# A sandwich of two expert layers and a chunked linear attention: a gate spread over four steps, a tanh in place of exp, a new order of work, and another head for the expert loops

**Profiler page.** One profiled execution on the slowest core, in us unless ns is written; L12 is line 12 of the kernel. 1 busy time (PEld: TensorE's weight loads), 2 busy tenths in 40 slices (PEclk: granted clock), 3 DMA queues, 4 the chain that ended last, 5 costly groups with the idle time before them and its releaser, 6 DMA issues. The chain is left out here.

```text
span 1469.7 us, 47209 instructions
## 1 busy us (share of the span) xinstructions
PE 1285.6 (87%) x17036; PEld 1169.3 (80%) x17036; DVE 1091.2 (74%) x2888; ACT 911.6 (62%) x1866; POOL 889.6 (61%) x1579
## 2 busy tenths in 40 slices
PE   7758996996669999999999999999999737996997
PEld 7758996996558888887888888888887627996996
DVE  7985672674768888989988899899887464762674
ACT  4516662772457777777777777777676325762773
POOL 3763672566365656676675776776757451673567
PEclk9979998998789999999999999999999758998999
DMA  8648866682012212232222232322222277876682
GB/s 245 214 132 252 295 225 235 221 276 75 18 26 44 49 42 58 54 76 73 65 74 69 66 73 58 76 68 67 68 63 58 86 214 220 270 241 216 232 284 87
DMA packets 218577, 193.41 MB, mean 132 GB/s; under 512 B 105188, under 2 KB 182250, under 8 KB 218352
## 3 DMA queue, kind: packets, MB, share of 16 engines
q1 hardware_dynamic: 184800, 114.06, 28.7%
q0 software_dynamic: 24576, 67.94, 12.7%
q10 hardware_dynamic: 8976, 8.40, 2.0%
HBM read 102.63 MB, written 94.01 MB: 134 GB/s over the span
## 5 line engine op out<-in xcount | busy, mean ns | idle before, releaser
L1727 DVE SCALAR_TENSOR_TENSOR raw_w<-attn_raw,taps,raw_w 128x256 f32<-128x256 f32 x576 | 241.7, 482 | 4.7 <-ACT raw_w L2133 4.6
L518 PE MATMUL ffn_both<-ws,ffn_xhi 128*128 x1152 | 204.8, 291 | 0.6
L518 PEld LDWEIGHTS ffn_both<-ws,ffn_xhi 128*128 128x128 f32 x1152 | 165.5, 193 | 3.4 <-issue 3.2
L2411 POOL TENSOR_TENSOR attn_inv<-attn_inv,attn_term 64x14 f32<-64x14 f32 (+6 forms) x448 | 137.6, 307 | 35.1
L1327 PE MATMUL attn_fr<-attn_xhi,wqkv 128*128 128x256 f32 x768 | 140.1, 292 | 3.6 <-ACT attn_bth L2140 2.0
L2408 POOL TENSOR_TENSOR attn_term<-attn_small,attn_inv 64x14 f32<-64x14 f32 (+6 forms) x448 | 122.8, 274 | 32.6
L541 PE MATMUL ffn_yb<-ws,ffn_hhi 128*128 x576 | 120.3, 292 | 6.5 <-DVE ffn_hlo L747 6.2
L2450 POOL TENSOR_TENSOR attn_factors<-attn_squared,attn_powers 128x10 f32<-128x10 f32 x28 | 55.1, 1969 | 111.1 <-DVE attn_squared L1825 111.1
L518 PE MATMUL ffn_both<-ws,ffn_xlo 128*128 x576 | 117.6, 286 | 0.0
L742 DVE TENSOR_TENSOR ffn_hid<-ffn_both,ffn_sil 128x512 f32<-128x512 f32 x72 | 49.8, 691 | 90.2 <-ACT ffn_sil L864 90.2
L1327 PEld LDWEIGHTS attn_fr<-attn_xhi,wqkv 128*128 128x128 f32 x768 | 110.4, 193 | 7.0 <-ACT attn_bth L2140 2.7
(11 more groups left out here) (340 smaller groups left out, 3837.7 us busy)
## 6 DMA issues: line engine op xcount, KB each, us to landing
ffn_xb<-second_rows SPq DMA_DIRECT2D x48, 259.0 KB
ffn_more_rows<-second_rows SPq DMA_DIRECT2D x48, 259.0 KB, 3.9
raw_w<-second_rows SPq DMA_DIRECT2D x40, 259.0 KB
ffn_more_rows<-first_rows SPq DMA_DIRECT2D x64, 131.0 KB, 2.5
attn_xin<-x_after_first ACTq DMA_DIRECT2D x32, 256.0 KB, 2.9
attn_xres<-x_after_first SPq DMA_DIRECT2D x32, 256.0 KB
x_after_attention<-attn_xres SPq DMA_DIRECT2D x32, 256.0 KB, 2.2
attn_xg<-x_after_attention SPq DMA_DIRECT2D x32, 256.0 KB, 3.6
```

The costliest lines, as they stand in the source:

```text
L518: last = pe.matmul(hp[:, j, :], (xhi, xlo)[b][:, k % 2, q, j * P:(j + 1) * P], ws[:, bass.ds(experts[j], 1), a, q].rearrange("p o d -> p ( ...
L1727: dve.scalar_tensor_tensor(acc[:, j, r], raw[:, j, r, :, tap:tap + P], taps[:, j, r, tap:tap + 1], acc[:, j, r], ALU.mult, ALU.add)\
L2411: pool.tensor_tensor(v[:, j + 1:, 0:j], v[:, j + 1:, 0:j], term[:, 0:k, 0:j], ALU.subtract)\
```

**Timings so far.**

| what | value |
|---|---|
| time before, median of 3 runs | 1471.06 us (1468.05 to 1474.2) |
| the profiled execution's own time | 1471.4 us |
| its span | 1469.7 us |
| PE (TensorE matmul) busy | 1285.6 us, 87% |
| DVE (VectorE) busy | 1091.2 us, 74% |
| ACT (ScalarE) busy | 911.6 us, 62% |
| POOL (GpSimd) busy | 889.6 us, 61% |
| mean granted TensorE clock | 0.945 |
| PE busy from 480 to 1040 us (attention) | 539.4 of 560 us |
| DVE busy from 480 to 1040 us | 498.6 of 560 us |
| PE busy from 50 to 100 us (first gate) | 31.7 of 50 us |
| DVE busy from 50 to 100 us | 42.0 of 50 us |
| PE busy from 1180 to 1220 us (between attention and second expert loop) | 13.0 of 40 us |

**Computes.**

```python
x = L0_attn_x                                     # (2, 4096, 256)
x = x + 0.5 * ffn(layernorm(x), gate_w, w1, w2, w3)
x = x + attn(layernorm(x), Wq, Wk, Wv, Wb, conv_q_w, conv_k_w, conv_v_w, rms_w, Wo)
x = x + 0.5 * ffn(layernorm(x), gate_w, w1, w2, w3)

def ffn(x):                                       # 8 experts, 2 per token
    scores = softmax(x @ gate_w)
    top_scores, top_idx = top_k(scores, 2)
    scale = zeros.at[tokens, top_idx].set(top_scores)
    xs = scale.T[:, :, None] * x[None]
    h = silu(xs @ w1) * (xs @ w3)                 # per expert, hidden 128
    return (h @ w2).sum(over experts)

def attn(x):                                      # 4 heads of 64, chunks of 64 tokens
    q, k, v = (silu(dwconv4(x @ W)) for W in (Wq, Wk, Wv)); q, k normalized; beta = sigmoid(x @ Wb)
    per chunk: A = I + tril(K*beta @ K.T, -1); T = inverse(A); W = T @ (K*beta); U = T @ (V*beta)
        mid = U - W @ S.T; O = Q @ S.T + (tril(Q @ K.T)) @ mid; S = S + mid.T @ K
    return rmsnorm(O) * rms_w @ Wo
```

**Change tried.** In the first layer's gate the three VectorE additions of the prefix over the tiles (`upto2`, `upto4`, `upto8`) are gone: TensorE adds them up with eight more matmuls of ones over shifted views. The row statistics of a later group are split in two halves, the first half ahead of `places`. In the attention the second layer's gate keeps its additions; its work, which lay in steps 1, 2 and 3 of four, now lies in steps 1, 2, 3 and 0, the softmax's Exp becomes a Tanh of half the argument on ScalarE with three more VectorE operations (exp(x) = (1 + t) / (1 - t)), and the order of calls in every engine's `body` is another one, that of the DMA queue too. In the expert loops the head of each of the two halves of a layer is another: VectorE makes the low part of the first step before it scales the next, it scales the third step in place of ScalarE, the first `up` comes ahead of `turn_rows` of the second step, which stands in its middle, and six matmuls that nothing reads stand before it.

```diff
-    pe.matmul(pos[:, 0:2 * GB * E], before[:], choice.rearrange("p r j e -> p r (j e)"),
-              start=True, stop=False, skip_group_check=True)
-    pe.matmul(pos[:, 0:2 * GB * E], ones[:],
-              upto8[:, :, GB - 1:2 * GB - 1].rearrange("p r j e -> p r (j e)"),
-              start=False, stop=True, skip_group_check=True)
-    pe.matmul(pos[:, 2 * GB * E:2 * (GB + 1) * E], ones[:], upto8[:, :, 2 * GB - 1, :],
-              start=False, stop=True, skip_group_check=True).then_inc(pos_done, 1)
+    pe.matmul(ranks_of[:, :, 0:GB], before[:], choice[:], start=True, stop=False, skip_group_check=True)
+    for later in range(1, GB + 1):
+        last = pe.matmul(ranks_of[:, :, later:], ones[:], choice[:, :, 0:GB + 1 - later],
+                         start=False, stop=(later == GB), skip_group_check=True)
+    last.then_inc(pos_done, 1)
...
 
 def turn_rows(k):
-    if k in (1, NSP + 1):
-        pe.wait_ge(xs_second, 1 if k == 1 else 2)
+    if k in (1, 2, NSP + 1, NSP + 2):
...
@@ -507,12 +502,17 @@
             last = pe.transpose(tr[:, q, j * P:(j + 1) * P], xs[:, k % 2, j, q * P:(q + 1) * P], ident[:])
     last.then_inc(tr_done, 1)
 
-def up(k, experts):
+def up(k, experts, head):
+    wait(pe, sil_ready, k)
+    wait(pe, hid_ready, k)
+    if head:
+        for _ in range(6):
+            pe.matmul(hp[:, 0, 0:P], ident[:], ident[:], start=True, stop=True, skip_group_check=True)
     pe.wait_ge(xhi_ready, k + 1)
     pe.wait_ge(xlo_ready, k + 1)
-    wait(pe, sil_ready, k)
-    wait(pe, hid_ready, k)
     for j in range(TPB):
+        if head and j == TPB // 2:
+            turn_rows(k + 1)
         for t, (a, b) in enumerate(TERMS):
...
@@ -569,11 +569,10 @@
 for start, end in HALVES:
     keep_busy(start)
     turn_rows(start)
-    turn_rows(start + 1)
     of = None
     for k in range(start, end):
         now = table_row(k, 0, mybir.EngineType.PE, E - 1)
-        up(k, now)
+        up(k, now, k == start)
         if k + 2 < end:
             turn_rows(k + 2)
...
 
         @block.vector
         def _(dve):
-def ln_stats(m):
+def ln_stats(m, h):
     wait(dve, stats_ready, m)
     wait(dve, row_made, 2 * (m - 3))
-    for j in range(GB):
-        if j % TPB == 0:
-            wait_x(dve, m, j // TPB)
+    wait_x(dve, m, h)
...
     dve.wait_ge(pick, n + 9)
     dve.tensor_reduce(rank2[:], ranked[:], AX.X, ALU.max).then_inc(pick, 1)
     dve.wait_ge(pick, n + 10)
-    dve.tensor_tensor(choice[:, 1], ranked[:], over(rank2[:]), ALU.is_equal).then_inc(pick, 1)
-    dve.wait_ge(pick, n + 11)
-    dve.tensor_tensor(upto2[:, :, GB:], choice, picked[:, :, GB - 1:2 * GB - 1], ALU.add).then_inc(pick, 1)
-    dve.wait_ge(pick, n + 12)
-    dve.tensor_tensor(upto4[:, :, GB:], upto2[:, :, GB:], upto2[:, :, GB - 2:2 * GB - 2], ALU.add)\
-       .then_inc(pick, 1)
-    dve.wait_ge(pick, n + 13)
-    dve.tensor_tensor(upto8[:, :, GB:], upto4[:, :, GB:], upto4[:, :, GB - 4:2 * GB - 4], ALU.add)\
-       .then_inc(mask_ready, 1)
+    dve.tensor_tensor(choice[:, 1], ranked[:], over(rank2[:]), ALU.is_equal).then_inc(mask_ready, 1)
 
 def scores(m):
...
         dve.tensor_tensor(lo, raw, hi.bitcast(F32), ALU.subtract).then_inc(attn_lo, 1)
 
 if first_stage:
-    for buf in (picked, upto2, upto4, upto8):
-        dve.memset(buf[:, :, 0:GB], 0.0).then_inc(cleared, 1)
     table.zeros(dve, cleared)
     for m in range(2):
-        ln_stats(m)
-    dve.wait_ge(cleared, 8)
+        for h in range(2):
+            ln_stats(m, h)
+    dve.wait_ge(cleared, 4)
     dve.wait_ge(consts, CONSTS)
     column_sums_out()
     rstds(0)
@@ -783,19 +773,22 @@
         row_ends(m)
         if m + 1 < NG:
             rstds(m + 1)
+        if m + 2 < NG:
+            ln_stats(m + 2, 0)
         places(m)
         if m + 2 < NG:
-            ln_stats(m + 2)
+            ln_stats(m + 2, 1)
     dve.wait_ge(row_part, ROWS * NG)
     table.work_out(dve, nextrow[:, NG % 2], tab, past, skipped, tab_step, tab_ready)
     for e in range(E):
         split_low(e)
 
 for start, end in HALVES:
-    second_scaled(start + 1)
     goals(start)
     low_part(start)
+    vector_scaled(start + 1)
     goals(start + 1)
+    vector_scaled(start + 2)
     low_part(start + 1)
     for k in range(start, end):
...
 for start, end in HALVES:
     scaled(start)
     high_part(start)
-    scaled(start + 2)
     high_part(start + 1)
     for k in range(start, end):
...
 
 def load_rows(v):
     n, c = v
-    if n < LAST - 1:
-        load_step(n, (c - 1) % 4)
-    if n == LAST - 1 and c in (1, 2):
-        for i in range(c - 1, 4 if c == 2 else 1):
-            load_step(n, i)
-    if n == LAST and c == 3:
+    if c == 1 and 0 < n < LAST:
+        load_step(n - 1, 3)
+    if n < LAST - 1 and c != 1:
+        load_step(n, (c - 2) % 4)
+    if (n, c) in ((LAST - 1, 2), (LAST, 3)):
         for i in range(4):
             load_step(n, i)
...
 def body(f, g, t, s, u, v):
     if g:
         spread_blocks(g)
+    if s:
+        if s[0] == NS - 1:
+            load_weights()
+    if g:
         take_blocks(g)
-    if v:
-        load_rows(v)
     if s:
         load_residual(s)
-        if s[0] == NS - 1:
-            load_weights()
         store_result(s)
     if g:
         collect_inverses(g)
         place_inverses(g)
+    if v:
+        load_rows(v)
 
...
         gate_turn(u)
     if t:
         second_products32(t)
+    if t and isinstance(t[0], int) and (t[0] == 0):
+        column_sums()
     if s:
         out_turn(s)
-    if t and isinstance(t[0], int) and (t[0] == 0):
-        column_sums()
     if u:
         gate_products(u, v)
     if t:
         first_products64(t)
-    if v and v[1] == 3 and v[0] != LAST - 1:
-        positions(v, u)
     if s:
         out_project(s)
     if t:
         second_products64(t)
     if f:
         turn_back(f)
+    if v and v[1] == 3 and (v[0] != LAST - 1):
+        positions(v, u)
 
...
 def gate_scores(v):
     n = v[0]
     dve.wait_ge(gexp_ready, n + 1)
+    dve.tensor_scalar(lexp[:], ltanh[:], -1.0, 1.0, ALU.mult, ALU.add).then_inc(gscl_part, 1)
+    dve.wait_ge(gscl_part, 5 * n + 1)
+    dve.reciprocal(lexp[:], lexp[:]).then_inc(gscl_part, 1)
+    dve.wait_ge(gscl_part, 5 * n + 2)
+    dve.scalar_tensor_tensor(lexp[:], ltanh[:], 1.0, lexp[:], ALU.add, ALU.mult).then_inc(gscl_part, 1)
+    dve.wait_ge(gscl_part, 5 * n + 3)
     dve.tensor_reduce(lsum[:], lexp[:, :, 0:E], AX.X, ALU.add).then_inc(gscl_part, 1)
-    dve.wait_ge(gscl_part, 2 * n + 1)
+    dve.wait_ge(gscl_part, 5 * n + 4)
     dve.reciprocal(scl[:, 0], lsum[:]).then_inc(gscl_part, 1)
-    dve.wait_ge(gscl_part, 2 * n + 2)
+    dve.wait_ge(gscl_part, 5 * n + 5)
     dve.tensor_tensor(scl[:, 1], lexp[:, :, E], scl[:, 0], ALU.mult).then_inc(gscl_ready, 1)
 
...
     if more:
         norm_stats(after(f))
+    if v and v[1] == (3 if v[0] == LAST else 0) and (v[0] != LAST - 1):
+        gate_scores(v)
     if f:
         conv(f, 0, 1)
+    if v and v[1] == 1:
+        gate_norm(v)
+    if f:
         conv(f, 0, 2, 3)
     if t:
         first_out16(t)
@@ -2027,49 +2032,46 @@
         out_norm(s)
     if t:
         second_out16(t)
-    if f:
-        conv(f, 1, 1, 2)
     if s:
         state_add(s)
     if g:
         lower_blocks(g)
+    if f:
+        conv(f, 1, 1, 2)
     if t:
         first_out32(t)
-    if v and v[1] == 1:
-        gate_norm(v)
     if s:
         out_scale(s)
     if f:
+        betas(f)
         conv(f, 1, 3)
         conv(f, 2, 1, 2)
-    if v and v[1] == 3 and v[0] != LAST - 1:
-        gate_scores(v)
-        gate_row_ends(v)
+        conv(f, 2, 3)
+    if v and v[1] == 2:
+        gate_second(v)
     if f:
-        betas(f)
-        conv(f, 2, 3)
         if isinstance(f[0], int) and f[0] == 0:
             clear_buffers()
-    if t and isinstance(t[0], int) and (t[0] == 0):
-        column_sums_out()
-    if v and v[1] == 3 and v[0] != LAST - 1:
-        gate_ends(v)
-    if v and v[1] == 2:
-        gate_second(v)
+    if v and v[1] == (2 if v[0] >= LAST - 1 else 3):
+        gate_sums(v)
     if more:
         norm_shift(after(f))
-    if v and v[1] == 3 and v[0] != LAST - 1:
-        gate_places(v)
-    if v and v[1] == 2:
-        gate_sums(v)
     if u:
         gate_stats(u)
     if s:
         residual(s)
+    if v and v[1] == (3 if v[0] == LAST else 0) and (v[0] != LAST - 1):
+        gate_row_ends(v)
     if v and v[1] == 1:
         gate_first(v)
     if u:
         gate_products_out(u, v)
+    if v and v[1] == 3 and (v[0] != LAST - 1):
+        gate_ends(v)
+    if t and isinstance(t[0], int) and (t[0] == 0):
+        column_sums_out()
+    if v and v[1] == (3 if v[0] == LAST else 0) and (v[0] != LAST - 1):
+        gate_places(v)
     if f:
         norms(f)
...
     if more:
         load_x(after(f))
     if f:
+        history(f)
         x_high(f)
         raw_out(f, 0)
         tap0(f, 0)
-        raw_out(f, 1)
     if s:
         mid_out(s)
...
-    if v and v[1] == 2:
-        gate_exps(v)
     if f:
```

(87 more changed lines are left out.)

**Estimate beforehand.** TensorE was taken to bound the attention. Gains of 11 (table loads), 2 (first gate), 6 (heads) and 4 us (residual) sum to 23, less 4 for other waits moving up: 1452 us from 1471.06, range 1436 to 1467.

**Outcome.** Slower: a run takes 1.9% more time than it did.

The changed kernel takes 1503.45 us (median of 10 runs, 1498.0 to 1508.79) against 1475.01 us for the kernel before in the same comparison. The ratio is 1.0192, with a 95% interval of 1.016 to 1.0225: slower, where 1452 us was forecast, 1.3% less than the 1471.06 us known then.

A forecast was written before the change was run, and what follows sets the result against it.

The forecast's parts named there:

- the bound that the new order can win back at most the 20.6 us that TensorE idles: Attention: TensorE, busy 539.4 of 560 us, bounds it; at most 20.6 us to win there, about 26 us over all.
- a delay of the state's recurrence by GpSimd: Attention: gate order and GpSimd scatters idle TensorE 1 us more in each of 32 steps, about 1480 us; slower: 0.09.
- The term for the table loads, 11 us: Attention's gate: Tanh needs no table of its own, so both 1.28 us loads go in all eight groups; 11 us gained.
- The sentence that the three more VectorE operations are hidden behind TensorE: Attention's gate: the three VectorE operations added for each group with the Tanh were taken as hidden behind TensorE.
- The heads, 6 us: Expert loops: up to 3.9 us in the first head, 1 to 2 us in each of three others; 6 us counted.
- The first head: Expert loops: low part waited and the second step's turning stood ahead of the first product; up to 3.9 us gained.
- The first gate, 2 us: First layer's gate: removed additions save almost 1 us a group, but GpSimd's scatters become the limit; about 2 of 7 us seen.
- The residual's load, 4 us: Near the attention's end: VectorE waited 4.39 us for a residual load behind row loads; putting it ahead gains 4 us.

**Why the prediction was wrong.**

The change was forecast to take 1452 us, 1.3% less; it took 1503.45 us against 1475.01 us, 1.9% more.

**The main cause was missed.** The new order of VectorE in the attention puts four convolution operations (1.66 us) behind the instruction that takes in the small blocks to be inverted. That instruction waits for a DMA that writes the blocks to memory and reads them back. Before, the convolutions and the state's addition filled the time until it landed; after, VectorE idles for it, 46.5 us in 29 steps against 6.4 us in 7, then makes up the convolutions, and what TensorE needs next comes late: TensorE waited 22.4 us for it from 480 to 1040 us, against 0.7 us before. With those convolutions alone put back ahead of the wait, the changed kernel took 0.9958 of the time before (0.9933 to 0.9982) in place of 1.0192. With the order of the row loads in the DMA queue put back too it took 0.9908 (0.9872 to 0.9944), so that order had at most a small part in it. With the convolutions alone moved behind it, the kernel before took 1.0242 (1.0177 to 1.0308). With them moved behind the state's addition, but still ahead of the wait, it took 0.9991. So the cause is shown from both sides: it is the wait with nothing in it, not the late convolutions as such.

**How an idle time of one or two us becomes that much** is read from the traces, and no run isolates it. In a 29.28 us step TensorE idled 2.44 us, and right after it the mean granted clock was 0.59 and then 0.73 over 10 us, so a part of that time was spent at 1.2 GHz in place of 2.4, where it had been at 1.00. The Trainium skill has TensorE's clock as a gate that goes by its activity (page "TensorE: Matmul & The Clock Gate", section "What's actually happening"); the trace agrees in so far as the low clock follows the idle time. Over all the attention's steps TensorE's idle time grew by 17.2 us (47.5 to 64.7 us), and its busy time for the same 11665 matmuls by 22.2 us (689.1 to 711.3 us), with the granted clock at 0.95 against 0.98. Together that is the 39.4 us by which the steps grew.

**The step that failed** is the bound that the new order can win back at most the 20.6 us that TensorE idles, read as if the order could hardly lose. The order's other side was named only as a delay of the state's recurrence by GpSimd, with 1480 us. The place was wrong: it was VectorE, at a wait for a DMA. And a delay was priced by TensorE's idle time alone, 1 us in each of 32 steps; measured, the idle time grew by only 17.2 us, but the matmuls took 22.2 us longer as well, so the steps grew by 1.3 us on the mean of 31 intervals (39.4 us), where the whole range ended at 1467 us. The order of the calls was in the diff, and the trace before shows how little slack there was. VectorE already waited at this place in 7 of 32 steps. In one of the others the issue of the blocks' read-back began at 803.25 us, and its taker began at 808.00 us without a wait. With the 3.2 us from the start of the issue to landing that the trace after has for this read, it lands near 806.5 us, an estimate from these rows: some 1.5 us of slack. By the updates of the read-back's semaphore in the trace before, the taker began 0.65 us after the landing on the mean of the 32 steps. The move took 1.66 us of work from ahead of the taker, and VectorE then waited 1.45 us there on the mean (46.5 us in 32 steps).

**The term for the table loads, 11 us, was not there for the Tanh by itself.** The loads did go: none is left at the gate, and in the changed kernel TensorE's wait for the silu behind them is gone, 9.1 us from 480 to 1040 us before. But Tanh alone, put into the kernel before, gave 0.9988 (0.9967 to 1.0009), and this wait fell only to 5.5 us. The sentence that the three more VectorE operations are hidden behind TensorE is what failed: the step with the Exp became 1.3 us shorter, the step with the three operations 1.0 us longer, and TensorE's waits for two of VectorE's results grew from 0.9 to 4.1 us. That VectorE, 89% busy in that stage, has too little room for them in that order is argued, not shown. With the whole new order but for the late convolutions and the late row loads, the attention's steps took 721.9 us against 736.6 us, with VectorE 93% busy; how much of that is the Tanh's, together with the gate's work over four steps, no run separates. The Trainium skill's page "ScalarE: Activation LUTs", in "What ACT_TABLE_LOAD costs", gives about 1283 ns for a load, which the trace before shows (1.28 us), and a drain of about 1380 ns beside it, which it does not: the load began at 786.08 us right behind the instruction ahead of it, which ended at 786.07 us, the Exp at 787.37 us, and the next load at 787.65 us. The measurement decides: a switch costs 1.28 us here.

**The heads, 6 us, were mis-sized, and a loss elsewhere hid it.** Before, the low part of a half's first step waited for the scaling of the second step's rows, whose load had not landed. In the second expert layer's second half it began 3.7 us after the high part was in place (1353.10 against 1349.39 us), and after the change at once. The two second halves gained 4.7 and 4.6 us, measured from the `hidden` ahead of them, about three times what was counted, and the second layer's first head 2.9 us from its first high part to its first `hidden` (10.3 to 7.4 us). The first head, counted at up to 3.9 us, gained about 1.3 us. The first layer's first half lost about 4 us again in its seventh and eighth step, where ScalarE waited 5.6 us for rows from memory against 3.3 us before; why stays open. The new expert layers, the first gate among them, with the old attention took 0.9951 (0.9924 to 0.9978), some 7 us less.

**The first gate, 2 us, had the wrong sign.** The last scatter began at 107.73 us against 104.29 us. The groups' period, 10.5 to 10.7 us before, did fall to GpSimd's own pace of 10.1 to 10.3 us in four groups, as forecast, but two groups took 12.1 and 12.9 us, and 12.4 and 12.1 us again in the run with the convolutions put back. In that part, from 20 to 62 us, VectorE waited 3.2 us for its input and 3.2 us for the logits, with TensorE at a granted clock of 0.50 from 50 to 56 us. What sets off these two groups was not tried.

**The residual's load, 4 us, went the other way.** The new order put the residual's load ahead of the row loads, but the weights' loads ahead of both. The wait moved to the last step and grew from 4.4 to 8.6 us; in the DMA queue and on VectorE after the change:

```profile
1219.88 5.11 SPq L196 DMA_DIRECT2D raw_w<-in_L_ffn_w_dram  x4
1225.04 2.03 SPq L198 DMA_DIRECT2D raw_w<-in_L_ffn_w_dram  x1
1227.18 1.91 SPq L1209 DMA_DIRECT2D attn_xres<-x_after_first  x1
...
1235.92 0.69 DVE L1836 TENSOR_TENSOR attn_xres<-attn_ob,attn_xres 128x512 f32<-128x512 f32 x1 [8.63 <-DMA attn_xres<-x_after_first]
```

From the last low part of the attention to its last residual the kernel took 84.6 us after against 79.5 us before. Four other traces with the old end have 79.3 to 82.8 us, and two with the new end 86.2 and 86.7 us. No run puts this order back by itself.

**What to carry to other kernels.**

In a program whose engines run fixed orders, look up for every moved call what the instruction behind it waits for and how much slack it had: work that stands ahead of a wait for a DMA fills time that would be idle, and, moved behind it, delays all that follows once the slack is used up. Here 1.66 us of work moved made the attention's steps 1.3 us longer on the mean. Where TensorE is the limit, price a delay by its idle time and by the lower clock that follows it. An engine at 89% beside one at 96% gave no room to hide work when the Tanh was tried alone, so cost both sides of a trade between engines, step by step. A change of many moves is best tried with its moves apart: here two calls exchanged back turned 1.9% slower into 0.4% faster.

**What was not expected of the hardware.**

A RECIPROCAL of 128x72 f32 on VectorE took 603 ns, where in the same step a TENSOR_SCALAR on the same shape took 280 and a SCALAR_TENSOR_TENSOR 233 ns, so one of the three operations made half of what the Tanh cost VectorE. And one idle time of TensorE of 2.44 us, in a stage where it was 96% busy before the change, was followed by a mean granted clock of 0.59 and 0.73 over 10 us; over all the steps more time was lost to slower matmuls (22.2 us) than to idle time (17.2 us).
